# A graph network's second gather from fp32r halves in borrowed tiles

### Which function is being tuned?

```python
x = layernorm(x + relu(adj_norm(adj) @ x @ W.T + b))       # first layer
s = x @ w_se.T + b_se                                      # 3 features a node
dist = sq[:, :, None] + sq[:, None, :] - 2.0 * einsum('bnd,bmd->bnm', s, s)
A = exp(-dist) * mask                                      # mask is adj
msg = relu(x @ w_msg.T + b_msg)
x_nmp = einsum('bnm,bmd->bnd', A, msg)                     # the gather
x_conv = relu(bn(conv1d_17(relu(bn(conv1d_1(x))))) + x)
x_in = concatenate([x_conv, x_nmp])                        # input of GRU gates with state x
x = layernorm(x + gru(x_in, x))
```

### Which lines change?

Graph 1's gather of each pair is made from halves. The masked exponentials are copied to fp32r in two halves of the blocks into the x1 tiles that the next pair will use (`mask_hi`, ScalarE), and their low part goes into the tile that holds the convolution's high signals (`mask_lo`, VectorE, once the last part of `conv2` is done). The ReLU of the messages writes fp32r directly, and `message_lo` makes their low part. `gather_halves` is four `split3` in place of four fp32 matmuls. On VectorE the next pair's second `scale_in` moves between the two `combine_mixed` in the pairs between the first and the last. Graph 0's gather stays as it was.

```diff
+        msg_h, msg_l = (sb(name, [P, NB, D], FP32R) for name in ("msg_h", "msg_l"))
+        em_l = sig_h[:].rearrange("p s k i -> p (s k i)")[:, 0:NB * N].rearrange("p (b n) -> p b n", b=NB)
+
+        def em_h(par):
+
+            return x1h_pair[1 - par], x1l_pair[1 - par]
...
+            def gather_halves(pair, par):
+
+                pe.wait_ge(eml_ok, pair + 1)
+                pe.wait_ge(msgl_ok, pair + 1)
+                for b in range(NB):
+                    mm = split3(bank(GATHER_BANK[1]), msg_h[:, b, :], msg_l[:, b, :], (em_h(par)[b // 2][:, b % 2, :], em_l[:, b, :]),
+                                b == 0, b == NB - 1)
+                mm.then_inc(nm_mm, 1)
...
-                gather(pair, 1)
+                gather_halves(pair, par)
...
             def message_out(pair, s):
                 act.wait_ge(mb_ok, of_pair(pair, 2 * s + 1, 4))
-                nc.scalar.activation(msg[:, s, :, 0:D], msg[:, s, :, 0:D], ACT.Relu).then_inc(msg_ok, 1)
+                nc.scalar.activation(msg_h[:] if s == 1 else msg[:, 0, :, 0:D], msg[:, s, :, 0:D], ACT.Relu).then_inc(msg_ok, 1)
+
+            def mask_hi(pair, par, first):
+
+                act.wait_ge(em_ok, after(pair, 1))
+                if not first:
+                    act.wait_ge(in_mm, after(pair - 1, 1))
+                for h in range(2):
+                    i = nc.scalar.activation(em_h(par)[h][:], em[1][:, 2 * h:2 * h + 2, :], ACT.Copy)
+                i.then_inc(emh_ok, 1)
...
                 message_out(pair, 0)
                 message_out(pair, 1)
+                if first:
+                    mask_hi(0, 0, True)
                 if not last:
                     degree(pair + 1, 1)
+                if not first:
+                    mask_hi(pair, par, False)
...
+            def mask_lo(pair, par):
+                dve.wait_ge(emh_ok, pair + 1)
+                dve.wait_ge(c2_mm, of_pair(pair, 4, 5))
+                for h in range(2):
+                    i = nc.vector.tensor_tensor(em_l[:, 2 * h:2 * h + 2, :], em[1][:, 2 * h:2 * h + 2, :], em_h(par)[h][:].bitcast(FP32), ALU.subtract)
+                i.then_inc(eml_ok, 1)
+
+            def message_lo(pair):
+                dve.wait_ge(msg_ok, after(pair, 1))
+                nc.vector.scalar_tensor_tensor(msg_l[:], msg[:, 1, :, 0:D], 0.0, msg_h[:].bitcast(FP32), ALU.max, ALU.subtract).then_inc(msgl_ok, 1)
...
                     second_shift(pair - 1, 1)
+                mask_lo(pair, par)
                 combine_mixed(pair, 0)
                 if first:
                     weights_lo(CONV2_WEIGHTS, GATE_WEIGHTS)
+                elif not last:
+                    scale_in(pair + 1, 1)
                 combine_mixed(pair, 1)
-                if not last:
-                    scale_in(pair + 1, 1)
+                if first:
+                    scale_in(1, 1)
+                message_lo(pair)
                 xc_lo(pair, 0)
```

More of the change, by code:

```diff
@@ L207, in gnn_kernel @@
             "b2h_ok nearh_ok farh_ok mixedh_ok b2l_ok nearl_ok farl_ok mixedl_ok").split())
-        square_ok, rows_hi, rows_lo, rows_dup, rows_ok, rows_mm, dR_ok, dL_ok, dist_mm, exp_ok, em_ok, nm_mm, nmh_ok, nml_ok = (sem(x) for x in (
-            "square_ok rows_hi rows_lo rows_dup rows_ok rows_mm dR_ok dL_ok dist_mm exp_ok em_ok nm_mm nmh_ok nml_ok").split())
+        square_ok, rows_hi, rows_lo, rows_dup, rows_ok, rows_mm, dR_ok, dL_ok, dist_mm, exp_ok, em_ok, emh_ok, eml_ok, msgl_ok, nm_mm, nmh_ok, nml_ok = (sem(x) for x in (
+            "square_ok rows_hi rows_lo rows_dup rows_ok rows_mm dR_ok dL_ok dist_mm exp_ok em_ok emh_ok eml_ok msgl_ok nm_mm nmh_ok nml_ok").split())
         c2_mm, b2_out_ok, gc_step, xch_ok, xcl_ok = (sem(x) for x in "c2_mm b2_out_ok gc_step xch_ok xcl_ok".split())
```

### Where does the old version spend its time?

One profiled execution on the slowest core, in us unless ns is written; L12 is line 12 of the kernel. 1 busy time (PEld: TensorE's weight loads), 2 busy tenths in 40 slices (PEclk: granted clock), 3 DMA queues, 4 the chain that ended last, 5 costly groups with the idle time before them and its releaser, 6 DMA issues.

```text
span 439.0 us, 6941 instructions
## 1 busy us (share of the span) xinstructions
PE 418.6 (95%) x2319; PEld 323.4 (74%) x2319; DVE 355.0 (81%) x887; ACT 265.8 (61%) x540; POOL 140.5 (32%) x134
## 2 busy tenths in 40 slices
PE   7967989999999999999999999999999999999992
PEld 5846946898478965889478975899478974889581
DVE  2478987898789987899689987899878987799645
ACT  3257853775556736767457746768358645765443
POOL 1245340424332270324423270323413261421213
PEclk9989999999999999999999999999999999999996
DMA  8940254107250255206361254305360173000011
GB/s 294 354 144 24 88 204 141 48 2 244 94 166 27 98 190 162 80 1 204 113 187 26 94 194 117 125 1 191 119 194 26 44 246 94 2 1 1 2 49 48
DMA packets 42772, 48.71 MB, mean 111 GB/s; under 512 B 1648, under 2 KB 25840, under 8 KB 42608
## 3 DMA queue, kind: packets, MB, share of 16 engines
q1 hardware_dynamic: 42736, 48.25, 33.6%
HBM read 44.05 MB, written 4.19 MB: 110 GB/s over the span
## 4 chain that ended last, share of the span: by engine, by line
PE 82%; DVE 7%; DMA 3%; issue 2%; ACT 1%; POOL 1%; SPq 1%; DVEq 0%; POOLq 0%; ACTq 0%
PE ps L344 17%; PE ps L345 16%; PE ps L346 16%; PE ps L373 10%; PE ps L479 10%; PE ps L419 3%; PE ps L379 3%; DVE em L1019 2%; DMA xT<-in_xT 2%; PE ps L429 2%; DMA adjT<-in_adjT 2%; PE ps L399 2%; PE ps L544 1%; PE ps L472 1%; POOL rstd L1302 1%
## 5 line engine op out<-in xcount | busy, mean ns | idle before, releaser
L1302 POOL TENSOR_TENSOR rstd<-rstd,neg_half 128x4 f32<-128x4 f32 x32 | 49.7, 1554 | 150.0 <-DVE rstd L890 146.5
L344 PE MATMUL ps<-sig_h,w2h 128*128 128x256 f32 x320 | 92.9, 290 | 0.3 <-issue 0.3
L345 PE MATMUL ps<-sig_l,w2h 128*128 128x256 f32 x320 | 90.8, 284 | 0.0
L346 PE MATMUL ps<-sig_h,w2l 128*128 128x256 f32 x320 | 90.8, 284 | 0.0
L344 PEld LDWEIGHTS ps<-sig_h,w2h 128*128 128x128 f32 x320 | 60.7, 190 | 3.8 <-issue 2.4
L345 PEld LDWEIGHTS ps<-sig_l,w2h 128*128 128x128 f32 x320 | 60.5, 189 | 0.3
L346 PEld LDWEIGHTS ps<-sig_h,w2l 128*128 128x128 f32 x320 | 60.5, 189 | 0.0
L479 PE MATMUL ps<-em,msg 128*128 128x512 f32 x128 | 57.4, 592 | 0.0
L373 PE MATMUL ps<-adjT,yd 128*128 128x512 f32 x112 | 49.6, 594 | 1.5 <-POOL adjT L1310 1.5
L759 ACT ACTIVATE xch<-gc 128x512 fp32r<-128x512 f32 x16 | 16.8, 1096 | 51.9 <-DVE gc L1052 51.9
L1348 POOL TENSOR_TENSOR gate_tiles<-gate_tiles,x1T 128x512 f32<-128x512 f32 x16 | 23.8, 1490 | 65.0 <-DVE gate_tiles L1082 60.5
(11 more groups left out here) (167 smaller groups left out, 964.1 us busy)
## 6 DMA issues: line engine op xcount, KB each, us to landing
adjT<-in_adjT SPq DMA_DIRECT2D x15, 1024.0 KB, 5.4
adjN<-in_adjN SPq DMA_DIRECT2D x14, 1024.0 KB, 5.7
adjT<-in_adjT SPq DMA_DIRECT2D x18, 256.0 KB, 4.1
xN<-in_xN SPq DMA_DIRECT2D x16, 256.0 KB, 2.8
out<-mixed SPq DMA_DIRECT2D x16, 256.0 KB, 2.6
em<-in_w2T SPq DMA_DIRECT2D x1, 1088.0 KB, 9.2
adjN<-in_adjN SPq DMA_DIRECT2D x2, 512.0 KB, 3.9
gate_tiles<-in_staged SPq DMA_DIRECT2D x1, 576.0 KB, 8.5
```

The costliest lines, as they stand in the source:

```text
L344: nc.tensor.matmul(o, wh, parts[0], start=start, stop=False)
L345: nc.tensor.matmul(o, wh, parts[1], start=False, stop=False)
L346: return nc.tensor.matmul(o, wl, parts[0], start=False, stop=stop)
L1302: nc.gpsimd.tensor_tensor(out_, src, neg_half[:, 0:out_.shape[1]], ALU.pow).then_inc(done, 1)
```

### How fast was the old version?

| what | before |
|---|---|
| time, median of 3 runs | 441.4 us (440.75 to 442.02) |
| the profiled execution: its own time, and its span | 440.8 us, 439.0 us |
| TensorE matmul busy | 418.6 us (95%) |
| VectorE busy | 355.0 us (81%) |
| ScalarE busy | 265.8 us (61%) |
| GpSimd busy | 140.5 us (32%) |
| mean granted TensorE clock | 0.988 |
| chain that ended last | PE 82%, DVE 7%, DMA 3% |

### What happened to the run time?

Run time went up by 2.5%.

The changed kernel takes 451.78 us (median of four runs, 451.14 to 452.67) against 441.07 us: the ratio is 1.0252, 95% interval 1.0222 to 1.0282. It is slower by 10.7 us. The profiled execution took 452.67 us, its span is 450.9 us.

The account below looks back on a forecast made before the run. The prediction took TensorE, 95% busy, to bound the kernel where the change acts. Middle pairs +8.4 us, last about +3 and first about -0.5 made some +10 us: 451 us, range 445 to 456, chance of slower 0.84.

Parts of the forecast that it names:

- The shorter gather saves 0.64 us a pair: Graph 1's gather on TensorE: twelve matmuls of 0.23 us take 2.8 us instead of 3.44, 5.1 us less over eight pairs.
- The saving does not reach the next pair, because the normalization behind `aggregate_through` sets the x1 transposes: Middle pairs: the gather's 0.64 us would offset the stall, but the normalization chain makes the x1 transposes 1.5 us late too.
- The prediction's way to the other side: With enough VectorE or ScalarE slack, `aggregate_out` is in time and eight shorter gathers alone count: 436.5 us; chance of faster 0.11.
- `aggregate_out` three microseconds later, TensorE stalled about 1.5 us: ScalarE's queue: `aggregate_out` ends near 219.9 instead of 216.96, turning TensorE's 1.5 us slack into a stall of about 1.5 us.
- Six middle pairs were put at +8.4 us: Sum over the six middle pairs: each about 1.4 us longer, 8.4 us together.
- The moved `scale_in` costs another 0.7 us: VectorE: the next `scale_in`, ahead of the second `combine_mixed`, delays the convolution's sum by another 0.7 us.
- The two copies on ScalarE fall into time that it waits: ScalarE: the two added copies, about 2.1 us, run in time that it waits.
- The first pair gains about 0.5 us: First pair: it has more slack, so its term is about -0.5 us.
- The last pair loses about 3 us to `mask_lo` and `message_lo` in full: Last pair: with no aggregation to hide behind, both VectorE steps come in full before its gates, about +3 us.

### Why was the prediction right, and where its steps missed?

The main cause of the measured 10.7 us is the place of `mask_lo`: 2.3 us of VectorE work ahead of the convolution's sum, which cost the six middle pairs 8.0 us. The sum came 2.84 us later, 0.60 of it by the moved `scale_in`, and through ScalarE's in-order queue so did `aggregate_out`, which had about 1.5 us of slack before TensorE needed it. With the same work moved behind the sum in all pairs but the first, and `scale_in` back in its old place, a middle pair took 49.96 us, against 51.40 in the changed kernel and 50.06 before. The kernel then took 443.94 us, 1.0108 times the kernel before, against 451.78 us and 1.0252. With `scale_in` alone put back it took 455.50 us, so that the gain comes from the place of `mask_lo`. What stays, 4.1 us, is mostly the last pair's separate cost, 3.0 us by the profile.

**The forecast as a whole**, 451 us in 445 to 456, holds: 451.78 us. The terms of its sum, +8.4, +3 and -0.5 us for the middle, last and first pairs, measured +8.03, +3.31 and +0.56 in the profiled executions. That the total came within 0.8 us is partly luck: the first pair's term was off by 1.1 us, and the measured terms add up to 11.9 us, not 10.7, as that execution of the changed kernel was 0.9 us over the median.

**The shorter gather saves 0.64 us a pair.** It saves 0.58 us on TensorE (2.86 us instead of 3.44).

**The saving does not reach the next pair, because the normalization behind `aggregate_through` sets the x1 transposes.** Right in the main, and it is the deeper reason why the change had little to win. With the low halves left out, so that VectorE's added work was gone and TensorE's kept, a middle pair took 0.24 us less than before, and the kernel 439.52 us, 1.3 us less, at the edge of the noise. The prediction's way to the other side, 436.5 us, counted all eight shorter gathers in full; without the delay the end moves by about a quarter of that.

**`aggregate_out` three microseconds later, TensorE stalled about 1.5 us.** `aggregate_out` came 2.85 us later, and `aggregate_through` 1.42 us later; the x1 transposes came 1.13 us later, not 1.5. One link was not named: the second aggregation itself began 0.45 us late, as `yd` came after `mask_lo` too, which the wait for `aggregate_out` hides. With `aggregate_out` moved ahead of the convolution's copies the kernel took 447.17 us and a middle pair 0.76 us less, and there the late `yd` kept the rest: `aggregate_through` 0.55 us and a middle pair 0.58 us over the kernel before. Six middle pairs were put at +8.4 us and measured +8.03.

**The moved `scale_in` costs another 0.7 us.** Wrong as a term of loss. It does delay the sum, by 0.60 us, but it brings `yd` forward by 1.39 us: with it put back in its old place a middle pair took 0.37 us more, and the kernel 455.50 us.

**The two copies on ScalarE fall into time that it waits.** Right in the middle pairs, where it still sat idle for 7.80 us; not in the first pair, where they stand ahead of the copies of the gate weights.

**The first pair gains about 0.5 us.** This step failed, by size and sign: it lost 0.56 us. In the changed kernel TensorE's first aggregation waited 1.84 us for GpSimd's self loops, 0.84 before, as that addition took 2.29 us instead of 1.27 beside `mask_lo`. That is not the whole cause. With the low halves left out this wait was 0.86 us again, and the pair still took 53.40 us from its convolution to the next, against 52.85 before and 53.45 in the changed kernel. There the second aggregation waited 1.57 us for `yd`, as VectorE had waited 3.26 us, instead of 1.55, for the copies of the gate weights behind `mask_hi`'s two, and the last step of the sum took 1.77 us instead of 0.69 beside a GpSimd addition.

**The last pair loses about 3 us to `mask_lo` and `message_lo` in full.** The size is right, 3.31 us, and so is the wait: the gather stood 3.10 us for `message_lo`, which comes behind `mask_lo` and the sum in VectorE's queue. What the prediction does not have is the clock: the gather then ran at a granted clock of 0.62, mostly 1.2 GHz, and the gates began as it ended, 3.38 us later in the pair than before. With `aggregate_out` moved ahead of the convolution's copies, which leaves the last pair's instructions as they are, the same gather followed the same wait at 2.4 GHz in the profiled execution, and the last pair was 1.02 us shorter; there the gates waited for ScalarE's normalization behind the sum, which `mask_lo` had made 2.27 us later, and no longer for `message_lo`. With `mask_lo` moved behind the sum the gather waited 3.11 us all the same, and the last pair took 51.30 us. With the plain gather in the last pair the profile has 3.56 us less there. By the median alone that run (450.80 us, scattered over 4.6 us) shows nothing, but together with `aggregate_out` moved ahead the same edit took the kernel from 447.17 to 444.12 us.

What stays open is which of the two delays sets the first pair's loss in the changed kernel, and whether `mask_lo` behind the sum together with the plain gather in the last pair would end below the kernel before; that was not tried.

### What carries over to other kernels?

When work for a faster matmul is added to another engine, look up what stands behind it in that engine's queue, and follow that result through the next in-order queue to TensorE: here 2.3 us used up a slack of 1.5 us two queues away, and moved behind the urgent result it cost a middle pair nothing. Before making a matmul shorter, check which chain sets the next thing that TensorE needs: here it started ahead of the gather, and let through 0.24 of the 0.58 us saved in a pair. A stage that runs once without neighbours, such as the last pair, needs a sum of its own.

### What did the runs show of the hardware?

A VectorE `tensor_tensor` with both inputs in SBUF and a GpSimd `tensor_tensor` hold each other up: begun 0.06 us behind VectorE, GpSimd's addition took 2.29 us instead of 1.27; begun 0.03 us ahead of it, VectorE's operation took 2.32 us instead of 1.22. The Trainium skill states this in "SBUF — State Buffer" under "Who interferes with whom": a VectorE instruction with two SBUF inputs contends with a GpSimd instruction that reads SBUF, and the one that comes second blocks until the first has ended. The trace agrees, with about 1 us on whichever came second.

TensorE's granted clock after the same gap was not the same in each execution. Four profiled executions, each of another kernel, have a wait of about 3.1 us ahead of the last pair's gather from halves: over that gather the clock averaged 0.62 in the changed kernel (matmuls 0.43 us apart at first), 0.62 with `scale_in` put back behind the sum, 0.64 with `mask_lo` behind the sum, and 1.00 with `aggregate_out` ahead of the convolution's copies (0.23 us apart).
